# Weight chunks of the output stage loaded in four parts, and two copies of running sums moved ahead of an exponential

**Trace summary.** How to read it: one execution, slowest core, us unless ns; L and a number is a source line. 1 busy time by engine, 2 the same in 40 slices (tenths; PEclk the granted TensorE clock), 3 DMA queues, 4 the chain that set the end, 5 groups by cost and what they waited for, 6 DMA issues and landing times.

```text
span 2358.1 us, 45896 instructions; the slowest of 8 cores (2332.5 to 2358.1 us)
## 1 busy us (share of the span) xinstructions
PE 2279.8 (97%) x15242; PEld 1217.1 (52%) x15242; DVE 1361.9 (58%) x2734; ACT 709.5 (30%) x1252; POOL 893.4 (38%) x864
## 2 busy tenths in 40 slices
PE   5999999999999999999999999999899999999998
PEld 2445555444468445544449655544345955554443
DVE  5225777656663577656564377665456346775444
ACT  3135555324300444422210144431221034442000
POOL 0100000111158877411137877711114887751110
PEclk9999999999999999999999999999999999999999
DMA  8999677888858999859994587769997567876552
GB/s 203 193 234 199 141 184 173 190 218 221 189 97 121 139 146 139 167 142 239 232 169 82 92 112 115 128 145 181 193 229 139 89 104 112 111 144 139 159 152 81
DMA packets 268564, 368.05 MB, mean 156 GB/s; under 512 B 169520, under 2 KB 169520, under 8 KB 260144
## 3 DMA queue, kind: packets, MB, share of 16 engines
q0 software_dynamic: 77632, 209.75, 45.2%
q1 hardware_dynamic: 171264, 121.67, 25.3%
q10 hardware_dynamic: 19440, 33.69, 6.6%
HBM read 402.78 MB, written 50.33 MB: 192 GB/s over the span
## 4 chain that ended last, share of the span: by engine, by line
PE 89%; DMA 6%; issue 1%; DVE 1%; ACT 1%; POOL 0%; DVEq 0%; SPq 0%; ACTq 0%; POOLq 0%
PE pj L1458 41%; PE pj L1532 24%; PE pj L1525 10%; PE pj L1475 9%; DMA y<-xys 3%; DMA xys<-x 1%; ACT xys L805 1%; PE px L1622 1%; DMA ring<-w_v 1%; PE pa L1604 1%; DMA xln<-x 1%; PE po L1641 1%; PE po L1638 1%; DMA ktok<-sgs 1%; DMA big<-otok 0%
## 5 line engine op out<-in xcount | busy, mean ns | idle before, releaser
L1458 PE MATMUL pj<-ring,big 128*128 128x512 bf16 x4992 | 1097.7, 381 | 25.3 <-DVE tf L1311 14.8
L1458 PEld LDWEIGHTS pj<-ring,big 128*128 128x128 f16 (+1 forms) x4992 | 487.4, 98 | 612.8 <-issue 44.3
L1532 PE MATMUL pj<-big,ring 128*128 128x512 f16 x2688 | 609.1, 379 | 17.3 <-ACT xys L805 11.3
L1532 PEld LDWEIGHTS pj<-big,ring 128*128 128x128 bf16 x2688 | 252.8, 98 | 303.0 <-issue 27.4
L719 POOL DMA_DIRECT2D y<-xys x128 | 74.8, 584 | 566.4 <-DVE xys L1333 521.2
L878 ACT ACTIVATE sgs<-tf 128x512 bf16<-128x512 f32 x128 | 80.4, 629 | 504.2 <-DVE tf L1311 434.2
L1525 PE MATMUL pj<-ring,big 128*128 128x128 bf16 x4032 | 226.6, 219 | 4.3 <-issue 4.3
L1475 PE MATMUL pj<-big,ring 128*128 128x512 f16 x1024 | 230.8, 379 | 0.0
L1525 PEld LDWEIGHTS pj<-ring,big 128*128 128x128 f16 x4032 | 225.8, 98 | 6.2 <-issue 4.7
L805 ACT COPY xys<-pj 128x512 f32<-128x512 f32 x144 | 84.1, 584 | 395.6 <-PE pj L1532 395.6
L1151 DVE SCALAR_TENSOR_TENSOR xys<-pj,lnr,xys 128x512 f32<-128x512 f32 x144 | 107.7, 748 | 143.8 <-ACT xys L805 91.7
(11 more groups left out here) (125 smaller groups left out, 2219.3 us busy)
## 6 DMA issues: line engine op xcount, KB each, us to landing
ring<-w_qk POOLq DMA_DIRECT2D x192, 256.0 KB, 7.0
stg<-w_f SPq DMA_DIRECT2D x32, 1024.0 KB, 7.6
ring<-wscf POOLq DMA_DIRECT2D x64, 512.0 KB, 8.9
xys<-x ACTq DMA_DIRECT2D x128, 256.0 KB, 5.9
y<-xys POOLq DMA_DIRECT2D x128, 256.0 KB, 7.9
xln<-x SPq DMA_DIRECT2D x28, 1024.0 KB, 11.3
ring<-wsco POOLq DMA_DIRECT2D x48, 512.0 KB, 8.2
ring<-w_vq POOLq DMA_DIRECT2D x72, 256.0 KB, 7.4
```

Of the source, the lines that this page charges most:

```text
L1458: last = tensor.matmul(bank[:, :], src(k, m), ring[c % 3][:, k * 512:(k + 1) * 512], start=(k == 0), stop=(k == NT - 1))
L1532: last = tensor.matmul(bank[:, :], weights(k), tokens(k, 0, 512), start=(k == 0 and fresh), stop=(k == 7), skip_group_check=add_on or k0 > ...
```

**Timings so far.**

| | before |
|---|---|
| time, median of 3 runs | 2358.2 us (2354.07 to 2363.95) |
| profiled execution, its own time | 2359.82 us |
| its span on the slowest core (core 2) | 2358.1 us |
| spans of all cores | 2332.5 to 2358.1 us |
| TensorE matmul busy | 2279.8 us (97%) |
| VectorE busy | 1361.9 us (58%) |
| ScalarE busy | 709.5 us (30%) |
| GpSimd busy | 893.4 us (38%) |
| DMA, mean | 156 GB/s |

**Reference program.**

```python
xn = layernorm(x)                         # x: (8, 4096, 2048) float32
q, k, v = xn@Wq + bq, xn@Wk + bk, xn@Wv + bv     # 16 heads of 128
qf, kf = elu(q) + 1, elu(k) + 1           # chunks of 128 tokens
kv_ex   = exclusive cumsum over chunks of kf^T v
ksum_ex = exclusive cumsum over chunks of sum(kf)
A   = causal(qf kf^T)
out = (qf kv_ex + A v) / (qf ksum_ex + A.sum + 1e-6)
s   = out @ Wo + bo
g   = silu((layernorm(xn)*ln_w + ln_b) @ ternary(W))
y   = x + s * g
```

**Change tried.** GpSimd loads a chunk that comes free in f and o in four parts: the first as before, the others two, four and six groups later (at the latest at the last group), each behind a wait for that group's matmuls. In quads 0 and 1, ScalarE copies the second sum before the first tile's exponential, and the third right behind it.

```diff
+FO_PIECES = {}
+for _i, _c in FO_LAST.items():
+    for _j in range(4):
+        FO_PIECES.setdefault(min(_i + 2 * _j, NG - 1), []).append((_c + 3, _j))
...
-            def load_chunk(c):
+            def load_chunk(c, j0=0, j1=4):
                 p, kind, n = chunk_of(c)
                 sl = c % 3
-                if c >= 3:
+                if c >= 3 and j0 == 0:
                     gpsimd.wait_ge(s_mm, chunk_done(c - 3))
...
-                    for j in range(4):
+                    for j in range(j0, j1):
...
-                for j in range(4):
+                for j in range(j0, j1):
                     gpsimd.dma_start(out=ring[sl][:, j * D:(j + 1) * D],
                                      in_=src[:, j * D:(j + 1) * D]
                                      ).then_inc(s_w[sl][j], 16)
...
-                    if i in FO_LAST:
-                        c = chunk_base(p + 1) - 8 + FO_LAST[i] + 3
+                    for c, j in FO_PIECES.get(i, ()):
+                        c += chunk_base(p + 1) - 8
                         if c < N_CHUNKS:
-                            load_chunk(c)
+                            if j > 0:
+                                gpsimd.wait_ge(s_mm, mm_group(p, i))
+                            load_chunk(c, j, j + 1)
...
             def quad(p, qd):
                 u = p * 32 + 2 * (qd - 2)
                 snapshot(p, qd, 0)
-                if qd >= 2:
-                    state_first(u, qd - 2)
+                if qd < 2:
+                    snapshot(p, qd, 1)
+                    evict_tile(p, qd, 0)
+                    snapshot(p, qd, 2)
+                    for e in range(1, 4):
+                        evict_tile(p, qd, e)
+                    return
+                state_first(u, qd - 2)
                 evict_tile(p, qd, 0)
                 snapshot(p, qd, 1)
```

**Estimate beforehand.** TensorE was taken to bound the kernel, so only its waits could be won: 2358.2 - 11 (copies) - 5 (f and o: 8 won, 3 lost) = 2342 us, range 2328 to 2359 us.

**After the run.** The edit cost 2.8% of the run time.

The time rose from 2358.1 us (2354.07 to 2363.95) to 2428.8 us (2414.74 to 2460.33): ratio 1.028, 95% interval 1.023 to 1.033. The ratio leaves out one execution of the change (2460.33 us) whose cores 0 to 3 had a lower granted TensorE clock (0.961 to 0.973), and the experiments are compared by the mean span of cores 4 to 7, over the executions in which each of these had 0.977 or more, as on their chips cores 0 to 3 had a lower clock with every kernel (0.987 or less in the mean of the four).

What follows compares the result with a forecast made beforehand.

Steps and rivals of the forecast that it cites:

- The copies: Quads 0 and 1 of three passes: copying sums ahead removes six TensorE waits of 1.9 us, saving 10 to 11 us.
- The late last part: f and o: an f chunk's last part, issued some 9.6 us before use, can come late; 3 us lost.
- the other side of the prediction: f and o: last parts take about 13 us, eight f loads cost 27 us, 2374 us; held unlikely (slower: 0.09).
- Shorter waits for x: f and o: loads in four parts compete less with small x loads, shortening TensorE's waits for f's eviction; 8 us won.
- unchanged in volume and spread more evenly: Load traffic in f and o, the reason given for holding the slower outcome of 2374 us unlikely.

**Why the prediction was wrong.**

**Faster by some 16 us was forecast (2342 us), 2428.8 us was measured.** The main cause of the loss is that the weight loads of f and o were issued later, in a stage where transfers land late. With the loads in four parts and nothing else changed, the kernel took 1.032 times the time before (1.028 to 1.036). The largest wait is TensorE's for the parts of f chunks: 23.9 to 31.5 us on each core, where before there was 0.4 us on one. The stage's DMA engines are full in its middle (a mean busy share of 1.03 to 1.11 from 1120 to 1200 us on a core with only the copies moved); that this makes the loads land late is argued from the traces and not shown by an edit.

**The copies: right.** 10 to 11 us were forecast from six waits of 1.9 us. With the copies moved alone the waits were gone, and cores 4 to 7, by whose mean span the experiments are compared, took 2331.6 us in place of 2343.1, 11.5 us less. The waits show the gain; its size in the span is known less well, as single executions of before lay between 2333.9 and 2352.9.

**The late last part: seen, and priced at a tenth. This is the first step that failed.** The prediction worked out a lead of 9.6 us for it, read in the trace that the part of a chunk loaded at once had landed some 28 us after issue, and still booked 3 us. On core 4 a last part that went out on time landed 22.1 us after issue, and TensorE waited 13.2 us. A landing of 28 us in the very stretch the change acts on was on record and was not used: even the other side of the prediction went by some 13 us. That other side, 27 us by late f parts, met the measured waits in the sum (27.7 us in the mean of cores 0 to 5), but was held unlikely. The match is in part luck: it assumed eight loads on each core that are some 3.4 us late, and TensorE waited for 39 chunks on the eight cores, 5.7 us each. Its time, 2374 us, is still 55 us short, as it left the waits for x as they were.

**Shorter waits for x: wrong in sign. This is the second.** 8 us were to be won, as smaller loads would compete less with the small x loads. TensorE's waits for evictions, which follow the addition of x, rose from 7.4 to 17.1 us (cores 0 to 5). The step that failed is "unchanged in volume and spread more evenly": the volume was moved later, up to the full stretch. With only the o chunks in parts, core 6 moved 235 GB/s in place of 258 in 20 us of the stage and 193 in place of 157 in the next 20, with TensorE running alike; then VectorE's waits for x came to 96.9 us a core in place of 43.6, and cores 4 to 7 took 37 us more than with the copies alone. That the y stores stood behind the parts in GpSimd's stream is not the reason: with the stores ahead of them the loss stayed (2370.1 us beside 2368.5). The idea was not empty: with only the f chunks in parts the waits for evictions were shorter, 2.3 us in place of 6.9 (one execution each), but the parts themselves cost 20.1 us of waits.

**The clock: not in the sum.** After each of its 35 waits of more than 5 us behind the first 100 us, counted over the eight cores, TensorE ran on at a granted clock of 0.50 to 0.56 over the next 3 us, the 1.2 GHz level. On cores 0 to 5 the mean clock fell from 0.993-0.996 to 0.983-0.987. The sum there: spans rose by 43.9 us (means 2343.0 and 2386.9). Waits account for 31.9: f parts 27.7, evictions 9.7, o parts 3.1, keys' transposes 2.7, less 11.3 for the copies. The remaining 12 us are the slower matmuls: the same 15242 were busy 7.8, 12.6 and 17.6 us longer on cores 1, 3 and 5, where every one is on record in both traces. On core 7, the slowest of the profiled execution, they were busy 39.5 us longer (2280.1 to 2319.6), some 30 us of it in one stretch of 160 us at 0.81 that two other executions of the change did without (2414.7 and 2428.1 us).

How the halves add, by the mean span of cores 4 to 7: the copies alone gave 2331.6 us; with the f chunks in parts beside them it was 2365.7 (34 us more), with the o chunks in parts 2368.5 (37 more), with those and the next pass's chunks 2377.4 (9 more). That makes 80; all loads in parts, with the copies as before, cost 65 (2343.1 to 2408.1). So they don't add in full; a TensorE that waits for f may give the other transfers time, which was not tested. Even with a part in every group, where f came nearly in time (2.4 us of waits), the loss was 0.9%, and 30 us on cores 4 to 7.

**What to carry to other kernels.**

If a stage's DMA engines are near full, as here, issue a prefetch when its buffer comes free: spreading it made no room here, it moved bytes later, to where the next loads stood. Before moving a load later, take the longest landing time that the trace shows in that stretch (28 us here), not the median (8.9 us), and compare it with the new lead (9.6 us). A long wait of TensorE cost its length and, behind it, matmuls at half the clock.

**What the runs showed of the hardware.**

- 12 matmuls after an 11.16 us wait took 0.44 us each, at a granted clock of 0.50; the clock was 0.95 over the 10 us that followed.
- Two of eight cores held a granted clock of 0.81, between the two levels, for 160 us of the quads in one execution, core 7 after a wait of 6.47 us for the keys; core 2, after one of 7.9 us, was back at 1.00 from 800 us on. What set it off stays open.
- Over one stretch of 40 us (1160 to 1200) core 6 moved 132 GB/s at a DMA share of 1.15 with the o chunks in parts, and 204 GB/s at 1.03 with the loads at once: engines at a share above 1 did not deliver a fixed rate here. Why is open. The Trainium skill ("DMA: Bandwidth & Descriptors", section "Issuing engines are not separate DMA queues") says that transfers started by different engines run on the same 16 DMA engines and interleave. The trace agrees as far as VectorE stood 12.91 us for an x load from ScalarE's queue in the stretch in which a weight part from GpSimd's queue was late.
